# Numerical features packed into 45 rows in both halves of the array, their eight products in one run behind a unit's second tile

**Profiler page.** How to read it: one execution, slowest core, us unless ns; L and a number is a source line. 1 busy time by engine, 2 the same in 40 slices (tenths; PEclk the granted TensorE clock), 3 DMA queues, 4 the chain that set the end, 5 groups by cost and what they waited for, 6 DMA issues and landing times.

```text
span 641.5 us, 8707 instructions
## 1 busy us (share of the span) xinstructions
PE 597.6 (93%) x3184; PEld 531.3 (83%) x3184; DVE 251.6 (39%) x450; ACT 259.4 (40%) x394; POOL 409.6 (64%) x423
## 2 busy tenths in 40 slices
PE   0196999899999999999999999999999999999998
PEld 0195998799999999989998888888888888888885
DVE  6345668623434514253063143162254144050223
ACT  4123456533645523364254233262344232261323
POOL 6777777777777777777777777777777774000000
PEclk9999899999999999999999999999999999999999
DMA  7749399899999768877776577777675576555500
GB/s 248 258 123 386 94 378 383 270 337 299 327 323 318 260 188 259 253 242 243 234 240 194 156 228 220 228 221 224 221 223 156 158 230 210 196 195 197 196 34 1
DMA packets 82968, 146.77 MB, mean 229 GB/s; under 512 B 14523, under 2 KB 15301, under 8 KB 82926
## 3 DMA queue, kind: packets, MB, share of 16 engines
q1 hardware_dynamic: 69604, 132.55, 60.3%
q0 software_dynamic: 13312, 13.66, 10.1%
q10 hardware_dynamic: 10, 0.01, 0.0%
HBM read 133.05 MB, written 13.12 MB: 228 GB/s over the span
## 4 chain that ended last, share of the span: by engine, by line
PE 56%; POOL 32%; issue 10%; DMA 1%; DVE 0%; ACT 0%; SPq 0%; DVEq 0%
POOL rows L268 32%; PE bank L577 17%; PE bank L576 17%; PE bank L578 17%; PE bank L587 1%; PE bank L586 1%; PE bank L592 1%; DMA rows<-emb,idx 1%; PE bank L606 1%; DMA par<-params 0%; PE bank L590 0%; PE bank L631 0%; ACT last_x L294 0%; DVE wide L433 0%; ACT prob L379 0%
## 5 line engine op out<-in xcount | busy, mean ns | idle before, releaser
L268 POOL DMA_INDIRECT rows<-emb,idx x416 | 407.9, 981 | 128.9 <-issue 126.2
L282 ACT CAST w_h<-w_in 128x1024 fp32r<-128x1024 f32 x125 | 129.2, 1048 | 228.6 <-DMA w_in<-w0e 80.2
L576 PE MATMUL bank<-x_h,w_h 128*128 128x512 f32 (+3 forms) x520 | 183.1, 352 | 10.0 <-DVE x_l L450 7.1
L577 PE MATMUL bank<-x_l,w_h 128*128 128x512 f32 (+3 forms) x520 | 182.4, 351 | 0.0
L578 PE MATMUL bank<-x_h,w_l 128*128 128x512 f32 (+3 forms) x520 | 182.3, 351 | 0.0
L576 PEld LDWEIGHTS bank<-x_h,w_h 128*128 128x128 f32 x520 | 100.1, 193 | 21.2 <-DVE x_l L450 7.7
L576 PE MATMUL bank<-even_h,w_h 128*128 128x512 f32 (+3 forms) x310 | 107.9, 348 | 0.2
L577 PEld LDWEIGHTS bank<-x_l,w_h 128*128 128x128 f32 x520 | 100.0, 192 | 9.7
L578 PEld LDWEIGHTS bank<-x_h,w_l 128*128 128x128 f32 x520 | 100.0, 192 | 9.6
L577 PE MATMUL bank<-even_l,w_h 128*128 128x512 f32 (+3 forms) x310 | 107.6, 347 | 0.0
L578 PE MATMUL bank<-even_h,w_l 128*128 128x512 f32 (+3 forms) x310 | 107.6, 347 | 0.0
(11 more groups left out here) (78 smaller groups left out, 463.6 us busy)
## 6 DMA issues: line engine op xcount, KB each, us to landing
w_l<-lo_kept SPq DMA_DIRECT2D x200, 256.0 KB, 3.4
w_in<-w0e SPq DMA_DIRECT2D x130, 256.0 KB, 5.2
w_in<-w SPq DMA_DIRECT2D x120, 256.0 KB, 4.4
lo_kept<-w_l SPq DMA_DIRECT2D x25, 512.0 KB, 6.6
rows<-emb,idx POOLq DMA_INDIRECT x416, 4.3
h_f<-w SPq DMA_DIRECT2D x1, 512.0 KB, 5.1
h_f<-w0n SPq DMA_DIRECT2D x1, 308.0 KB
cat_in<-cat SPq DMA_DIRECT2D x1, 208.0 KB, 2.4
```

The costliest lines, as they stand in the source:

```text
L268: pool.indirect_dma_start(rows[q][:, c, :], None, emb, bass.IndirectOffsetOnAxis(ap=idx[:, at:at + 1], axis=0)).then_inc(rows_here[q], 16)
L282: nc.scalar.copy(w_h[:, s, :], w_in[:, s, :]).then_inc(w_hi, 1)
L576: nc.tensor.matmul(dst, wh[:, cols], xh, start=False, stop=False)
L577: nc.tensor.matmul(dst, wh[:, cols], xl, start=False, stop=False)
```

**Timings so far.**

| what | value |
| --- | --- |
| time, median of 3 runs | 644.09 us (643.99 to 644.73) |
| the profiled execution: time, span | 643.29 us, 641.5 us |
| TensorE matmul busy | 597.6 us, 93% of the span, 3184 matmuls |
| VectorE, ScalarE, GpSimd busy | 39%, 40%, 64% of the span |
| granted TensorE clock, mean | 0.995 of full speed |
| numerical products | 40 matmuls, 8 in each unit |

**Computes.**

```python
emb = emb_tables[table_ids, cat_features]
emb_flat = transpose(emb, (1, 0, 2)).reshape(2048, 26 * 64)
x = concatenate([numerical_features, emb_flat], axis=1)      # 2048 x (13 + 26 * 64)
linear_out = relu(x @ w_wide + b_wide)
h = x
for w, b in ((w0, b0), (w1, b1), (w2, b2), (w3, b3)):        # widths 1024, 1024, 512, 256
    h = relu(h @ w + b)
dnn_out = h @ w4 + b4
return sigmoid(dnn_out + linear_out)
```

**Patch.** The numerical operands no longer lie 32 rows apart with zeros up to row 127. Three copies of the 13 features now lie at rows 0, 13 and 32 of a block of 45 rows, and a second block of the same kind at row 64; the weights have the same form. VectorE multiplies the input by a column of ones and zeros, which leaves the copy at row 13 (of the weights, at row 32) and, written as fp32r, rounds it; what it then subtracts from the input turns that copy into the low part and leaves the other two as they are. ScalarE's copies and GpSimd's clearing of both operands go. Each numerical matmul uses 45 rows of one half, bank by bank in the order 0, 1, 3, 2, 4, 5, 7, 6, odd banks in the upper half. All eight stand in one run behind the products of the second input tile, and the first input tile opens the banks. The numerical weights are loaded behind the first four weight tiles.

```diff
--- before.py
+++ after.py
@@ -36,7 +36,11 @@
 NB = M0 + M1 + M2 + M3
 COL_W4, COL_WW, COL_WN, COL_BW, COL_B4 = NB, NB + M3, NB + M3 + KT0, NB + M3 + KT0 + 1, NB + M3 + KT0 + 2
 COL_AT = COL_B4 + 1
-COLS = COL_AT + 2 * Q
+COL_MX, COL_MW = COL_AT + 2 * Q, COL_AT + 2 * Q + 1
+COLS = COL_MW + 1
+HALF = P // 2
+ROWS = BLK + NUM
+NROWS = HALF + ROWS
 
 
 def before(u, size):
@@ -101,9 +105,10 @@
         last_x = sb("last_x", [P, UNIT])
         x_h = sb("x_h", [P, XS, 2, UNIT], F32R)
         x_l = sb("x_l", [P, XS, 2, UNIT], F32R)
-        num_in = sb("num_in", [BLK + NUM, UNIT])
-        num_x = sb("num_x", [P, UNIT], F32R)
-        num_w = sb("num_w", [P, D0], F32R)
+        num_in = sb("num_in", [NROWS, UNIT])
+        num_x = sb("num_x", [NROWS, UNIT], F32R)
+        num_m = sb("num_m", [NROWS, UNIT], F32R)
+        num_w = sb("num_w", [NROWS, D0], F32R)
         wide = sb("wide", [P, UNIT])
         wide_h = sb("wide_h", [P, UNIT], F32R)
         wide_l = sb("wide_l", [P, UNIT], F32R)
@@ -136,6 +141,7 @@
         rows_turned, last_placed = sem("rows_turned"), sem("last_placed")
         x_hi, x_split = sem("x_hi"), sem("x_split")
         num_hi, num_split = sem("num_hi"), sem("num_split")
+        wn_hi, wn_split = sem("wn_hi"), sem("wn_split")
         wide_added, wide_hi, wide_split = sem("wide_added"), sem("wide_hi"), sem("wide_split")
         w_hi, w_split, w_used = sem("w_hi"), sem("w_split"), sem("w_used")
         summed, h_hi, h_split = sem("summed"), sem("h_hi"), sem("h_split")
@@ -180,14 +186,14 @@
 
             return ap.bitcast(F32)
 
-        wn_in = h_f[0:2 * BLK + NUM, 0:2, :].rearrange("p s n -> p (s n)")
+        wn_m = even_h[0:NROWS, 0:2, :].rearrange("p s n -> p (s n)")
+        wn_in = h_f[0:NROWS, 0:2, :].rearrange("p s n -> p (s n)")
         w3_in = h_f[:, 2:4, :].rearrange("p s n -> p (s n)").rearrange("p (k n) -> p k n", k=M2)
 
         @block.sync
         def _(sp):
             sp.dma_start(cat_in[:], cat).then_inc(cat_here, 16)
             sp.dma_start(par[:], params).then_inc(params_here, 16)
-            sp.dma_start(wn_in, w0n).then_inc(wn_here, 16)
             sp.dma_start(num_in[:, 0:UNITS[0]], num_t[:, 0:UNITS[0]]).then_inc(num_here, 16)
 
             sp.dma_start(w3_in, w3.rearrange("(k p) n -> p k n", p=P)).then_inc(w3_here, 16)
@@ -244,6 +250,8 @@
                         if u > 0:
                             for k in range(lo_ahead(LAG_END - 1) if u == 1 and kt == LAG_END else kt, kt + 1):
                                 load_lo(u, k)
+                    if u == 0 and kt == WS - 1:
+                        sp.dma_start(wn_in, w0n).then_inc(wn_here, 16)
                     if n_next and kt == ST1:
                         sp.wait_ge(num_split, u + 1)
                         sp.dma_start(num_in[:, 0:n_next], num_t[:, before(u + 1, 1):before(u + 1, 1) + n_next]).then_inc(num_here, 16)
@@ -253,8 +261,6 @@
         @block.gpsimd
         def _(pool):
             pool.memset(raw(ones[:]), 1.0).then_inc(const_set, 1)
-            pool.memset(raw(num_w[:]), 0.0)
-            pool.memset(raw(num_x[:]), 0.0).then_inc(const_set, 1)
 
             def gather(u, n, n_next):
                 b, b6 = before(u, BLK), before(u, 2 * BLK)
@@ -301,10 +307,6 @@
                     x = last_x[:, 0:n] if q == QF else turned[:, b, 0:n]
                     nc.scalar.copy(x_h[:, q % XS, b, 0:n], x).then_inc(x_hi, 1)
 
-            def split_num(u, n):
-                act.wait_ge(num_here, 16 * (u + 1))
-                nc.scalar.copy(num_x[0:BLK + NUM, 0:n], num_in[:, 0:n]).then_inc(num_hi, 1)
-
             def evacuate(u, n, layer):
 
                 dst, t0 = (even_h, odd_h, even_h, odd_h)[layer], FIRST[layer]
@@ -331,7 +333,6 @@
 
             def start_unit(u, n):
                 split_x(u, n, 0)
-                split_num(u, n)
 
             def unit(u, n, n_next):
                 for q in range(XS, Q):
@@ -382,9 +383,6 @@
 
             act.wait_ge(w3_here, 16)
             nc.scalar.copy(w3_h[:], w3_in).then_inc(fixed_hi, 1)
-            act.wait_ge(wn_here, 16)
-            act.wait_ge(const_set, 2)
-            nc.scalar.copy(num_w[0:2 * BLK + NUM, :], wn_in).then_inc(fixed_hi, 1)
             act.wait_ge(params_here, 16)
             for kt in range(WS):
                 split_w(0, kt)
@@ -461,12 +459,13 @@
                                             ALU.subtract).then_inc(x_split, 1)
 
             def split_num(u, n):
-                dve.wait_ge(num_hi, u + 1)
+                dve.wait_ge(num_here, 16 * (u + 1))
+                nc.vector.tensor_scalar(num_m[:, 0:n], num_in[:, 0:n], par[0:NROWS, COL_MX:COL_MX + 1], None, ALU.mult).then_inc(num_hi, 1)
                 dve.wait_ge(wide_added, ADDS * u + 2)
                 nc.vector.scalar_tensor_tensor(wide[0:NUM, 0:n], num_in[0:NUM, 0:n], par[0:NUM, COL_WN:COL_WN + 1], wide[0:NUM, 0:n],
                                                ALU.mult, ALU.add).then_inc(wide_added, 1)
-                nc.vector.tensor_tensor(num_x[2 * BLK:2 * BLK + NUM, 0:n], num_in[0:NUM, 0:n], raw(num_x[0:NUM, 0:n]),
-                                        ALU.subtract).then_inc(num_split, 1)
+                dve.wait_ge(num_hi, u + 1)
+                nc.vector.tensor_tensor(num_x[:, 0:n], num_in[:, 0:n], raw(num_m[:, 0:n]), ALU.subtract).then_inc(num_split, 1)
 
             def evacuate(u, n, layer):
 
@@ -551,12 +550,14 @@
             dve.wait_ge(idx_ready, 2)
             dve.wait_ge(fixed_hi, 1)
             nc.vector.tensor_tensor(w3_l[:], w3_in, raw(w3_h[:]), ALU.subtract).then_inc(fixed_lo, 1)
-            dve.wait_ge(fixed_hi, 2)
-            nc.vector.tensor_tensor(num_w[BLK:BLK + NUM, :], wn_in[0:NUM, :], raw(num_w[0:NUM, :]), ALU.subtract).then_inc(fixed_lo, 1)
             for kt in range(WS):
                 split_w(kt)
             start_unit(0, UNITS[0])
             split_x(0, UNITS[0], 1)
+            dve.wait_ge(wn_here, 16)
+            nc.vector.tensor_scalar(wn_m, wn_in, par[0:NROWS, COL_MW:COL_MW + 1], None, ALU.mult).then_inc(wn_hi, 1)
+            dve.wait_ge(wn_hi, 1)
+            nc.vector.tensor_tensor(num_w[:], wn_in, raw(wn_m), ALU.subtract).then_inc(wn_split, 1)
             each_unit(unit)
 
         @block.tensor
@@ -570,10 +571,10 @@
                     pe.wait_ge(w_hi, STREAM * u + kt + 1)
                     pe.wait_ge(lo_here[s], 32 * lo_loads(u, kt))
 
-            def products(dst, wh, wl, m, xh, xl, stop):
+            def products(dst, wh, wl, m, xh, xl, stop, start=False):
 
                 cols = m if isinstance(m, slice) else slice(m * P, (m + 1) * P)
-                nc.tensor.matmul(dst, wh[:, cols], xh, start=False, stop=False)
+                nc.tensor.matmul(dst, wh[:, cols], xh, start=start, stop=False)
                 nc.tensor.matmul(dst, wh[:, cols], xl, start=False, stop=False)
                 return nc.tensor.matmul(dst, wl[:, cols], xh, start=False, stop=stop)
 
@@ -596,25 +597,28 @@
 
                 s, xs, b, stop = slot(u, kt), kt // 2 % XS, kt % 2, kt == KT0 - 1
                 for m in tiles:
-                    last = products(bank[m][:, 0:n], w_h[:, s, :], w_l[:, s, :], m, x_h[:, xs, b, 0:n], x_l[:, xs, b, 0:n], stop)
+                    last = products(bank[m][:, 0:n], w_h[:, s, :], w_l[:, s, :], m, x_h[:, xs, b, 0:n], x_l[:, xs, b, 0:n], stop,
+                                    start=kt == 0)
                     if stop:
                         last.then_inc(summed, 1)
                 return last
 
-            def numerical(u, n, m):
-
-                nc.tensor.matmul(bank[m][:, 0:n], num_w[:, m * P:(m + 1) * P], num_x[:, 0:n], start=True, stop=False)
+            def numerical(u, n):
+
+                pe.wait_ge(num_split, u + 1)
+                if u == 0:
+                    pe.wait_ge(wn_split, 1)
+                for m in (0, 1, 3, 2, 4, 5, 7, 6):
+                    rows_of = slice(m % 2 * HALF, m % 2 * HALF + ROWS)
+                    nc.tensor.matmul(bank[m][:, 0:n], num_w[rows_of, m * P:(m + 1) * P], num_x[rows_of, 0:n], start=False, stop=False)
 
             early, fifth, late = (0, 1, 2, 3, 7), (4,), (5, 6)
 
             def begin(u, n):
 
-                pe.wait_ge(num_split, u + 1)
                 if u > 0:
                     for t in (FIRST[3] - 2, FIRST[3] - 1):
                         wait_relu(pe, u - 1, t)
-                for m in early:
-                    numerical(u, n, m)
                 pe.wait_ge(x_split, KT0 * u + 1)
                 wait_w(u, 0)
                 input_tile(u, n, 0, early)
@@ -633,17 +637,14 @@
 
             def unit(u, n, n_next):
 
-                for m in fifth:
-                    numerical(u, n, m)
                 input_tile(u, n, 0, fifth)
                 pe.wait_ge(x_split, KT0 * u + 2)
                 wait_w(u, 1)
                 input_tile(u, n, 1, early + fifth)
                 wait(pe, logits_read, u)
-                for m in late:
-                    numerical(u, n, m)
```

(28 more changed lines are left out.)

**Outcome.** The edit cost 3.2% of the run time.

The changed kernel takes 665.75 us (median of 4 runs, 661.84 to 666.32) against 644.04 us for the kernel before (median of 4 runs beside it): a ratio of 1.032, 95% interval 1.029 to 1.035, 21.7 us slower. The profiled execution took 665.97 us with a span of 664.2 us. 642.4 us was predicted.

A forecast was written before the change was run, and what follows sets the result against it. TensorE was taken to bound the kernel from about 130 us on, waits for data before that. Units 2 to 4 -2.6, unit 1 +0.3, switches +0.6: -1.7 us, so 642.4 us, range 641.3 to 645.0 us.

The forecast's parts named there:

- The longer numerical copy, and pairs that overlap only in part: In a full DMA stage and in TensorE's numerical pairs: may take a few tenths of a us more, outside the sum.
- The strongest way to end slower: Pairs don't overlap: units 2 to 4 save nothing, unit 1 shows +0.85 us, switches +0.6 us, giving 645.5 us.
- Switching between full-height and smaller products: On TensorE, next matmul starts after 0.31 instead of 0.226 us: about 0.1 us each way, in four units +0.6 us.
- A unit of 512 rows saves 0.9 us less 0.2: Units 3 and 4, TensorE: half of 8 x 0.226 us goes, -0.9 us each, before switches of 0.1 us each way.
- Unit 0 gains nothing: Unit 0: TensorE has idled 4.99 us for gathered rows at 63.11, and that moment stays; no gain.
- Unit 1 loses 0.3 us: Unit 1: six of eight products were hidden in waits; now all follow them, 0.57 us where 0.28 showed, +0.3 us.
- unit 2, in which TensorE did not wait, gains 0.8 less 0.2: Unit 2: no wait, so half of 8 x 0.20 us goes, -0.8 us, before switches of 0.1 us each way.
- VectorE's extra multiply stands far ahead of its use: VectorE's added multiplication comes long before its result is needed; no time was put on it in the sum.

**Why the prediction was wrong.**

**The main cause of the 21.7 us is the number of rows in which the features are loaded, 109.** With nothing but these loads changed in the old kernel, 109 rows instead of 45, it took 664.56 us instead of 644.09; with the changed kernel's operands padded to 112 rows, and so with more bytes, it took 648.61 us instead of 665.75. The bytes are not the reason, the count is: 109 is a prime, 45 and 112 have divisors. The 109 packets of the load for unit 2 ran one behind another and took 9.28 us, at most two at once; 112 packets took 3.34 us with up to 13 at once, and the 45 of the old kernel 1.81 us with up to seven. The Trainium skill, "DMA: Bandwidth & Descriptors", section "Why a DMA increments its semaphore by 16 and not by 1", says that a DMA issued by SyncE is cut over the largest number of engines up to 16 that divides its outer dimension; by it 45 rows go over 15 engines, 112 over 16 and 109 over one. The packets and the two pairs of times agree with that rule.

What followed is the load queued behind: the weight tile issued next had 11.00, 13.94 and 11.36 us in the chain of waits in units 1, 2 and 3, where such a load lands in 4.5 us in the median. ScalarE, which converts this tile before it evacuates the first layer, waited 8.91 us for it in unit 1. TensorE, which needs the evacuated layer, stood 6.75, 3.22 and 3.01 us in units 1, 2 and 3, and then ran some 3 to 6 us at the lower clock (granted share 0.50 from 182 to 186 us). The stretches of units 1, 2 and 3, each from the first matmul of the wide part near one unit's end to the same matmul of the next, grew by 9.3, 5.3 and 5.6 us.

Point by point; "the padded kernel" is the changed kernel with 112 rows instead of 109:

- *The longer numerical copy, and pairs that overlap only in part, were given "a few tenths".* The copy is the step that failed. It was taken as a slightly longer transfer, and what is queued behind it was not priced. The features in 109 rows cost some 17 us in the changed kernel and 20.5 us when put alone into the old one.
- *The strongest way to end slower* was sought in TensorE, pairs of products in the two halves of the array that don't overlap, at 645.5 us. Pairs do overlap: eight 512-column products take 1.13 us in two halves and 2.05 us in one. With all eight in one half the padded kernel took 650.37 instead of 648.61 us.
- *Switching between full-height and smaller products costs 0.1 us each way, 0.6 us in all.* About right: 0.08 us going in, 0.11 us coming out, by the distances from start to start. For four units that is 0.8 us, as 0.1 us each way would be too; the sum had 0.6. The Trainium skill, "TensorEngine Tiling (Array Packing)", section "Key Properties", says that a change of the tiling mode drains the engine; the longer distances at both ends of the run agree with that.
- *A unit of 512 rows saves 0.9 us less 0.2.* Mis-sized: a pair costs 0.28 us, not 0.226. The run of eight costs 1.34 us with its switches, against 1.81 before, and unit 4 became 0.43 us shorter, padded or not; unit 3 of the padded kernel 0.44 us.
- *Unit 0 gains nothing.* Right, but it can lose: the first matmul of the wide part, near the unit's end, stood at 118.43 us in the old kernel, at 118.50 to 120.74 us in the profiles of the padded kernel and its variants, and at 121.33 us with 109 rows. Why it varies is open.
- *Unit 1 loses 0.3 us, and unit 2, in which TensorE did not wait, gains 0.8 less 0.2.* Wrong even without the stall: in the padded kernel their stretches are 99.50 and 129.51 us, 2.9 and 1.6 us longer than before. In the old kernel the chain that ended last runs through GpSimd's gathers for 32% of the span, the last of them at about 271 us, so up to the end of unit 2's first layer they and TensorE finish together. A saving on TensorE is worth little there, and a later gather can cost. In the padded kernel the gathers are 5.0 us late at the start of unit 2 and 5.7 us at its end (156.36 to 161.35, 272.35 to 278.00 us).
- *VectorE's extra multiply stands far ahead of its use.* Moving the multiplication to ScalarE left the padded kernel at 648.69 us, so on VectorE it cost nothing that shows.

What stays open are the 4.5 us by which the padded kernel still loses. In its profile they arise in units 1 and 2, together with the late gathers; that the gathers are their cause is argued and not shown. Neither the old places of the products (649.47 us) nor the multiplication on ScalarE (648.69 us) removes them, and the gather that starts unit 2 stayed at 161.07 and 162.95 us. In the old kernel with 109-row loads it came at 157.93 us, so lateness of that size goes with the changed kernel. Of the 5.0 us, 2.3 are there at the last gather of unit 0, and about 2 come with one gather of 3.26 us near 101 us. Left as suspects are VectorE's subtraction over 112 instead of 13 rows, the preparation of the numerical weights after the start, and the larger loads; loads of 112 rows in the old kernel were not tried.

**What to carry to other kernels.**

Before a load changes its number of rows, look at the divisors of the new number: here 109 rows, a prime, cost some 17 us where the matmuls saved 0.4 us in a unit, and three rows of padding repaired it. Only 45, 109 and 112 rows were run. Price a small transfer by what is queued behind it, and follow an engine that works in order (here ScalarE: tile conversion, then evacuation) to whoever waits for its next instruction. Where the chain of waits names another engine for a third of the span, a saving on the busiest engine may count only in the stages that the other has already left, as here in units 3 and 4.

**What the runs showed of the hardware that was not expected.**

- Two 45-row products in different halves don't take the time of one: a pair takes 0.28 us at 512 columns, a full-height product 0.226. Products of 45 rows that stay in one half take 0.26 us each, more than full-height ones.
- With a single load of 191 to 218 KB in 109 rows ahead of it, the next weight tile had 11 to 14 us in the chain of waits. A load of 196 to 224 KB in 112 rows had itself landed after 4.7 to 6.6 us. The packets of the first ran one behind another (191 KB in 9.28 us), those of the second up to 13 at once (196 KB in 3.34 us).
- A gather that takes 0.94 us undisturbed took 3.26 us while VectorE worked without a pause from 98.34 to about 103.7 us. One of 2.9 to 3.3 us starts between 101 and 104 us in all six profiles of the changed kernel and its variants, and none of that length is in the two of the old kernel. The Trainium skill, "GPSIMD Engine Reference", section "Key points", says that GpSimd shares its SBUF interfaces with VectorE and that instructions of VectorE with two SBUF inputs contend with it; these rows agree, though near 102 us of the old kernel a gather of 0.94 us went through beside the same instructions, so the contention is not constant, and no run tested it as the cause.
